# The eighth chunk's softmax beside the seventh chunk, and the sampling table transposed in blocks of 128 positions

**Profiler page.** One profiled execution on the slowest core, in us unless ns is written; L12 is line 12 of the kernel. 1 busy time (PEld: TensorE's weight loads), 2 busy tenths in 40 slices (PEclk: granted clock), 3 DMA queues, 4 the chain that ended last, 5 costly groups with the idle time before them and its releaser, 6 DMA issues. The chain is left out here.

```text
span 5242.5 us, 80450 instructions
## 1 busy us (share of the span) xinstructions
PE 4870.6 (93%) x26816; PEld 2651.5 (51%) x26816; DVE 4392.3 (84%) x11212; ACT 2298.3 (44%) x5430; POOL 2282.8 (44%) x2311
## 2 busy tenths in 40 slices
PE   7879999999999999999999999899999999988888
PEld 4545554555545555455554555445554455544443
DVE  5847898788887889888897888978888788888998
ACT  2244444344443444434444344444444344444554
POOL 0004444344443444444444444534444344445776
PEclk9989999999999999999999999999999999999999
DMA  5437789778897787977888777887888877789998
GB/s 168 144 107 255 263 277 317 270 258 279 268 325 264 259 281 270 328 255 263 273 287 310 253 269 271 296 299 257 274 272 302 289 255 276 267 310 329 386 398 350
DMA packets 493125, 1451.51 MB, mean 277 GB/s; under 512 B 47396, under 2 KB 117420, under 8 KB 492460
## 3 DMA queue, kind: packets, MB, share of 16 engines
q0 software_dynamic: 331776, 1208.11, 66.6%
q1 hardware_dynamic: 160940, 238.27, 13.1%
HBM read 1309.60 MB, written 136.59 MB: 276 GB/s over the span
## 5 line engine op out<-in xcount | busy, mean ns | idle before, releaser
L741 POOL DMA_INDIRECT G<-table,IDX x2304 | 2281.9, 990 | 2920.3 <-DVE V L1392 2163.1
L760 PE MATMUL ps<-VT,s_wconv 128*128 128x512 f32 x4608 | 2286.1, 620 | 32.3 <-DVE R L1176 32.3
L1392 DVE SCALAR_TENSOR_TENSOR V<-G,WT,V 128x256 f32<-128x256 f32 x4608 | 2020.6, 479 | 123.3 <-DVE V L1392 4.1
L1120 ACT ACTIVATE VT<-ps 128x512 f32<-128x512 f32 x1152 | 686.4, 596 | 2361.6 <-PE ps L966 2360.6
L760 PEld LDWEIGHTS ps<-VT,s_wconv 128*128 128x128 f32 x4608 | 826.3, 194 | 852.5 <-issue 819.3
L1385 DVE SCALAR_TENSOR_TENSOR V<-G,WT 128x256 f32<-128x256 f32 x2304 | 1007.9, 478 | 109.2 <-ACT G L1109 54.4
L966 PEld LDWEIGHTS ps<-s_ident,V 128*128 128x128 f32 x4608 | 570.6, 143 | 777.5 <-issue 772.6
L1109 ACT ACTIVATE G<-G,WT 128x256 f32<-128x256 f32 x1850 | 840.1, 499 | 106.3 <-DMA G<-table,IDX 105.3
L1140 DVE TENSOR_TENSOR E<-ps,s_band 128x512 f32<-128x512 f32 x1024 | 647.7, 682 | 282.3 <-PE ps L822 215.2
L966 PE MATMUL ps<-s_ident,V 128*128 128x128 f32 x4608 | 708.1, 277 | 95.6 <-DVE V L1392 93.0
L798 PE MATMUL ps<-XN,s_wqk 128*128 128x512 f32 x1024 | 484.6, 602 | 22.9 <-ACT XN L1022 22.4
(11 more groups left out here) (101 smaller groups left out, 2729.1 us busy)
## 6 DMA issues: line engine op xcount, KB each, us to landing
table<-E SPq DMA_DIRECT2D x384, 176.0 KB
G<-table,IDX POOLq DMA_INDIRECT x2304, 6.2
X<-in_x SPq DMA_DIRECT2D x64, 512.0 KB, 7.5
x<-X SPq DMA_DIRECT2D x64, 512.0 KB, 6.8
R<-x SPq DMA_DIRECT2D x64, 512.0 KB
out<-R SPq DMA_DIRECT2D x64, 512.0 KB
G<-in_x SPq DMA_DIRECT2D x56, 512.0 KB, 4.0
s_wconv<-in_wconv SPq DMA_DIRECT2D x1, 2304.0 KB, 8.9
```

What stands on the lines that cost most here:

```text
L741: e.indirect_dma_start(G[a % NG][:, :], None, T[b % 2], bass.IndirectOffsetOnAxis(ap=IDX[:, col:col + 1], axis=0)).then_inc(d_g[a % NG], 16)
L760: mm = e.matmul(CV[oh][:, :], s_wconv[:, h, t, oh * P:(oh + 1) * P], VT[U % 2][:, h, :], start=(t == 0 and h == 0), stop=(t == 8 and h == 1))
L1120: e.activation(VT[U % 2][:, :, 2 * P * pair:2 * P * (pair + 1)], BK[banks.place[use]][:, :].rearrange("p (h n) -> p h n", h=2), ACT.Copy). ...
L1392: e.scalar_tensor_tensor(vt[:, :], gt[:, q * C:(q + 1) * C], WT[:, col, q:q + 1], vt[:, :], ALU.mult, ALU.add).then_inc(lerp[q - 1], 1)
```

**Timings so far.**

- time, median of 3 executions: 5242.19 us (5242.18 to 5245.3)
- profiled execution: 5244.37 us, span 5242.5 us
- TensorE matmul (PE) busy: 4870.6 us, 93% of the span
- TensorE weight load (PEld) busy: 2651.5 us, 51%
- VectorE (DVE) busy: 4392.3 us, 84%
- ScalarE (ACT) busy: 2298.3 us, 44%
- GpSimd (POOL) busy: 2282.8 us, 44%
- mean granted TensorE clock: 0.979

**Task.**

```python
x = x + layer0(group_norm(x))
x = x + layer1(group_norm(x))

# layer0: 3x3 neighbourhood attention, 4 heads of 64 channels
qkv = einsum('oc,bchw->bohw', w_qkv, x); q, k, v = split(qkv, 3)
logits = einsum('bhdl,bhdkl->bhkl', q, patches3x3(k))        # 9 logits per pixel and head
attn   = softmax(logits, axis=2)
kernel = w_kg @ qkv + b_kg                                    # 9 more weights per pixel and head
out    = w_proj @ (alpha * (kernel . patches3x3(v)) + beta * (attn . patches3x3(v)))

# layer1: modulated deformable 3x3 convolution
om = conv3x3(x, w_off) + b_off                                # 18 offsets, 9 masks per pixel
v  = bilinear samples of x at (base + offset), times sigmoid(mask)   # 9 taps, 256 channels
out = einsum('bckhw,ock->bohw', v, w)
```

**Modification.** It has two parts.

- `mix` loses its softmax steps to a new stream, `soften`. For the chunks 0 to 6 they run at the same place as before. For chunk 7 they follow that chunk's scores in `last_scores`, beside chunk 6's `mix`; `mix` of chunk 7 begins with two empty steps. Chunk 7's 22 empty steps between its softmax steps (3, 3, 10, 3, 3) become 5, all after `soft.mix`.
- `table_blocks` cuts the image's 4224 table positions into 33 blocks of 128, and gives each chunk those that end within its rows: 4, 4, 4, 5, 4, 4, 4, 4. Before, each chunk had 6 blocks of 88. With two channel halves a block takes two TensorE transposes: 66 for an image where there were 96. Two blocks share a PSUM bank, one ScalarE copy (17 for an image, 24 before) and two DMA issues (34, 48 before). The bytes written are the same.

```diff
@@ -131,15 +131,27 @@
         yield from hop(TURN)
         yield ("lt", b, c)
 
-    def mix(b, c):
-
-
-        alone = HOP if c == NCH - 1 else 0
+    def soften(b, c):
+
+
         if c == 0:
             yield from hop(CHAIN)
         for kind in ("soft.max", "soft.exp", "soft.mix", "soft.turn", "soft.out"):
             yield (kind, b, c)
-            yield from hop(CHAIN if kind == "soft.mix" and c in (0, NCH - 2) else 2 * CHAIN if kind == "soft.mix" and alone else alone)
+            yield from hop(CHAIN if kind == "soft.mix" and c in (0, NCH - 2, NCH - 1) else 0)
+
+    def last_scores(b, c):
+
+        yield from scores(b, c)
+        yield IDLE
+        yield from soften(b, c)
+
+    def mix(b, c):
+        alone = HOP if c == NCH - 1 else 0
+        if c < NCH - 1:
+            yield from soften(b, c)
+        else:
+            yield from hop(2)
         while c > 0 and (b, c - 1) not in have_x1:
             yield IDLE
         for hp in range(2):
@@ -188,7 +200,7 @@
             if c + 2 < NCH:
                 now.append(qkv(b, c + 2))
             if c + 1 < NCH:
-                now.append(scores(b, c + 1))
+                now.append(scores(b, c + 1) if c + 1 < NCH - 1 else last_scores(b, c + 1))
             if c > 0:
                 now.append(project(b, c - 1))
             if b == 0 and c + 1 < NB:
@@ -334,18 +346,18 @@
         elif kind == "proj.end":
             banks.give(("pj", g, 1))
         elif kind == "tp":
-            for i in range(3):
+            for i in range(len(table_blocks(s[2]))):
                 banks.take(("tp", g, i))
         elif kind == "om":
             if s[3] == 0:
-                for i in range(3):
+                for i in range(len(table_blocks(s[2]))):
                     banks.give(("tp", g, i))
-                for n in range(2):
-                    prods.take(("tt", g, n))
+                    if i % 2 == 0:
+                        prods.take(("tt", g, i // 2))
                 banks.take(("om", g))
         elif kind == "om.out":
             banks.give(("om", g))
-            for n in range(2):
+            for n in range((len(table_blocks(s[2])) + 1) // 2):
                 prods.give(("tt", g, n))
         elif kind == "ot":
             banks.take(("ot", g))
@@ -400,6 +412,13 @@
 
 FOR_TAPS = {ODD: (2, 8, 2), EVEN: (0, 8, 6)}
 BY_TILE = {OWN: (0, 4, 10), BORDER: (8, 4, -6)}
+
+
+def table_blocks(c):
+
+    last = lambda n: min((RO * (n + 1) + 1) * EW, H * EW) // P
+    lo, hi = last(c - 1) if c > 0 else 0, last(c)
+    return [list(range(k, min(k + 2, hi))) for k in range(lo, hi, 2)]
 
 
 def runs(g):
@@ -606,13 +625,15 @@
 
         def need_rows(e, k, g):
 
-            n = sum(2 - key[2] for key, v in prods.place.items() if v == k and key[0] == "tt" and key[1] <= g)
+            n = sum(len(table_blocks(key[1] % NCH)[2 * key[2]:2 * key[2] + 2])
+                    for key, v in prods.place.items() if v == k and key[0] == "tt" and key[1] <= g)
             if n > 0:
                 e.wait_ge(d_t[k], 32 * n)
 
         def rows_of(g, i):
 
-            return E[prods.place["tt", g, i // 2]][0:88, CH * (i % 2):CH * (i % 2 + 1)]
+            n = len(table_blocks(g % NCH)[i])
+            return E[prods.place["tt", g, i // 2]][:, CH * (i % 2):CH * (i % 2) + C * n]
 
         def norm_parts(j, b):
 
@@ -689,12 +710,12 @@
                     g = b * NCH + c
                     if b > 1:
                         e.wait_ge(lerp[2], 2 * PAIRS * (b - 1))
-                    for i in range(3):
+                    for i, blocks in enumerate(table_blocks(c)):
                         e.wait_ge(*freed(("tp", g, i)))
                         k = prods.place["tt", g, i // 2]
                         for half in range(2):
-                            pos = (RO * c + 1 - half) * EW + 176 * i
-                            dst = T[b % 2][pos:pos + 176, half * C:(half + 1) * C].rearrange("(a p) c -> p a c", p=88)
+                            pos = (1 - half) * EW + P * blocks[0]
+                            dst = T[b % 2][pos:pos + P * len(blocks), half * C:(half + 1) * C].rearrange("(a p) c -> p a c", p=P)
                             e.dma_start(dst, rows_of(g, i).rearrange("p (a c) -> p a c", c=C)).then_inc(d_t[k], 16)
                 elif kind in ("turn", "conv.end"):
                     b, m = s[1], s[2] if kind == "turn" else PAIRS
@@ -909,14 +930,15 @@
                     e.wait_ge(fill, g + 1)
                     e.wait_ge(edge, edges_by(b, c))
                     flat = kv_view(g)[:, :, :, :].rearrange("p h r w -> p h (r w)")
-                    for i in range(3):
+                    for i, blocks in enumerate(table_blocks(c)):
                         use = ("tp", g, i)
                         need_bank(e, use)
-                        for a in range(2):
+                        for a, block in enumerate(blocks):
                             for h in range(2):
-                                pos = EW + 88 * (2 * i + a)
-                                mm = e.transpose(BK[banks.place[use]][0:88, (2 * a + h) * P:(2 * a + h + 1) * P],
-                                                 flat[:, h, pos:pos + 88], s_ident[:, :])
+
+                                pos = P * block - (RO * c - 1) * EW
+                                mm = e.transpose(BK[banks.place[use]][:, (2 * a + h) * P:(2 * a + h + 1) * P],
+                                                 flat[:, h, pos:pos + P], s_ident[:, :])
                         mm.then_inc(filled(use)[0], 1)
                 elif kind == "om":
                     b, c, jj = s[1:]
@@ -1077,11 +1099,11 @@
                 elif kind == "om" and s[3] == 0:
                     b, c = s[1:3]
                     g = b * NCH + c
-                    for i in range(3):
+                    for i, blocks in enumerate(table_blocks(c)):
                         use = ("tp", g, i)
                         e.wait_ge(*filled(use))
                         need_prod(e, ("tt", g, i // 2))
-                        e.activation(rows_of(g, i), BK[banks.place[use]][0:88, :], ACT.Copy).then_inc(freed(use)[0], 1)
+                        e.activation(rows_of(g, i), BK[banks.place[use]][:, 0:C * len(blocks)], ACT.Copy).then_inc(freed(use)[0], 1)
                 elif kind == "om.out":
                     b, c = s[1:]
                     g = b * NCH + c
```

**Estimate beforehand.** The prediction took TensorE's matmul queue to bound the kernel. Table 22, softmax in woven fronts 10, first image 4 and fewer empty steps 2 sum to 38 us less, so 5204 us, range 5178 to 5234 us.

**Effect.** Change in run time: -1.7%.

The changed kernel takes 5153.36 us (median of 8 runs, 5151.11 to 5154.48); the kernel before, run beside it, 5243.62 us (8 runs, 5239.3 to 5245.49). The ratio is 0.9828, 95% interval 0.9817 to 0.9839: 90 us faster, over twice the forecast.

What follows compares the result with a forecast made beforehand.

Steps and rivals of the forecast that it cites:

- TensorE bounds the kernel: Where both parts act, TensorE busy in 93% of the span: its saved work counts nearly in full, ScalarE's 33 us as nothing.
- Table, 22 us: Table transposes on TensorE: 528 instead of 768, at 126 to 154 ns each, 16 to 30 us less, say 22.
- Softmax, 10 us in the woven fronts: Seven woven fronts: TensorE's waits for copied softmax weights and the chain's end gone, 20 us, some returning at chunk seven; 10 counted.
- Fewer empty steps, 2 us: TensorE's 42.8 us wait for the bilinear sums, where the front gives too little: fewer empty steps take back 2 us.
- First image, 4 us: First image's front: the same two softmax waits of TensorE, 4.6 and 1.8 us, counted as 4 us gained.
- The way to the other side: Chunk 7's chain queues on VectorE, holding TensorE 4 us more per image; wide loads eat table's gain: 5255 us; slower 0.04.

**Why the prediction was right in direction and wrong in size.**

The forecast was 5204 us (5178 to 5234). Measured were 5153.4 against 5243.6 us before, 90 us instead of 38.

**Main cause of the outcome.** Two things add up. The larger: an empty step does no work and only sets the pace at which one image's front (layer 0 and the offset phase) is dealt out between the steps of the other image's sampling. Dropping 9 of 260 such steps per image moved the front's steps to other places between the sampling's steps, and in the second norm and the offset phase, which gave 12 of the 13 us gained in the period read, TensorE then waits less and keeps its clock. The changed kernel with the old 260 empty steps, the softmax chain still in its new place, took 5209.2 us, 56 us more. That it is the places and not the number is shown by two runs: with 266 empty steps per image, 6 more than the kernel before, it took 5153.4 us, and with 255, 5 fewer than before, 5262.8 us. The smaller: 240 fewer transposes on TensorE. With as many of them done twice, the changed kernel took 5192.1 us, about 40 us more. Apart, the two parts of the change gave 45 us (softmax) and 29.5 us (table).

**"TensorE bounds the kernel, so work taken off it comes off the time; ScalarE's does not."** Right. With the 56 ScalarE copies given back the kernel took 5150.1 us, no more than without; with the 240 transposes given back, 5192.1 us.

**Table, 22 us.** The direct term was right: 96.9 us of transposes became 71.2 us, 25.7 us within the 16 to 30 named. What was missed is the clock. The 240 transposes given back cost 32 us of their own and another 14 us in the 4608 unchanged convolution matmuls (2248.3 to 2262.0 us), as the mean granted clock went from 0.984 to 0.980. Alone the table part gave 29.5 us, on top of the softmax part some 40 us.

**Softmax, 10 us in the woven fronts, by taking two waits as gone.** This step failed, in mechanism. One of the two waits, TensorE's for the end of the softmax chain on VectorE (4.8 us in six fronts), was laid to the eighth chunk because it comes once per image. In the period read (one image's sampling beside the next one's front) it belongs to the third chunk, so moving the eighth chunk's chain could not take it away, and it stayed (5.4 us):

```profile
2438.34 0.40 PE L858 MATMUL ps<-s_idb,CB 128*128 128x128 bf16 x4 [0.80 <-DVE CB L1285]
```

The other, for ScalarE's copy of the softmax weights (12.9 us), did stand at the eighth chunk and did go. But its going was worth nothing by itself: with 260 empty steps the chain's new place removed it, TensorE was idle 11 us less and busy 12 us longer, and the time was the same. With 251 empty steps it is absent with the chain in either place, and with 266 and the chain in the new place it is 12.9 us again, now at the seventh chunk. The wait of the selections (the matmuls that spread the softmax weights) for VectorE's products grew from 27.3 to 43.4 us, also with the number of empty steps rather than with the chain: it is 39.7 us with the old place and 251 empty steps, 23.2 us with the new place and 260. Layer 0 as a whole was 1 us shorter per period. With 260 empty steps, moving the chain beside the seventh chunk was worth nothing measurable: 5209.2 us, as with the table part alone. With 251, the chain back in its old place gave 5172.9 us, so that there the place was worth 20 us. TensorE's wait for the bilinear sums is 14 us longer there (56.1 against 41.9 us) and the mean granted clock lower (0.981 against 0.984). Whether that comes from hidden latency or again from the places of layer 0's steps, no run separates.

**Fewer empty steps, 2 us.** This is the term that was mis-sized, and the main one: 2 us forecast, 56 us measured. It was read as TensorE's wait for the bilinear sums (42.8 us before, 41.9 us after: unchanged). The effect was elsewhere. The transpose of the offset map waited 41.5 us for ScalarE's copy before and 21.5 us after, since a `turn` of the sampling (a pair's convolution and transposes of samples, on TensorE) now stands between the copy and the transpose in five chunks of eight instead of one. The norm's matmuls waited 16.7 us for VectorE before and 5.0 us after. And the norm, the offset phase and what follows ran at granted clocks of 1.00 where they had 0.91, 0.99 and 0.96 in the period shown. Of the 56 us, 41 us are busy time of TensorE for the same work and not the waits themselves. The lower mean clock (0.979 against 0.984) would account for some 27 us of them, an estimate from the two means; for the rest no row gives a cause.

**First image, 4 us.** The waits named (4.6 and 1.8 us) shrank to 0 and 1.0 us. The first image's front ended sooner by the difference of the first gathers, 391.3 against 383.0 us: 8 us, table included.

**The way to the other side (5255 us: the chain holds TensorE 4 us more per image, wide weight loads eat the table's gain).** It did not come. Its figure does not follow from its terms: 4 us in each of seven woven fronts with no gain from the table would be 5270 us. A 128-position transpose costs 135 ns and not 154, and the selections' longer wait (16 us over six fronts) came for the most part with the number of empty steps and not with the chain's place. But a kernel of 5263 us does lie close by, 4 empty steps per image away, for a reason that the prediction did not have.

**What stays open.** Which of the places matter most. Between the two kernels that lie 109 us apart (255 and 266 empty steps), TensorE's busy time for the same work differs by 37 us (4860.9 against 4824.2 us, mean clocks 0.975 and 0.981) and its idle time by 74 us. All its waits over six fronts differ by 65 us (207 against 142), the offset map's by 35 us of these (50.4 against 15.6). And the kernels with 255 and 260 empty steps have the offset map's wait equally often, 42 times, and still lie 54 us apart. No run moved the map's copy against the sampling's `turn` alone, so that wait's own price is argued from the timeline and not isolated.

**What to carry to other kernels.**

Where a static list of steps weaves two streams into in-order queues, adding or removing a step, even an empty one, moves the steps of one stream against those of the other. Before crediting such a change to what it moved on purpose, list which pairs of dependent steps far behind it gained or lost a step between them; and time it at two or three neighbouring numbers of empty steps, since one number alone can show the fall of the steps and not the idea. On a bounding TensorE, work removed can be worth more than its own duration if the granted clock is below full: here 240 transposes of 32 us were worth about 40 us. And before a wait that comes once per image is laid to one chunk, look up in the timeline which chunk it stands at.

**What the runs showed of the hardware.**

- TensorE's granted clock was lower where there were more small gaps, in one period looked at. With waits of 1.2 us on average, one in each of seven chunks, the offset phase ran at 0.97 (255 empty steps); with three such waits of 0.9 us (266) at 1.00. The kernel before, with seven waits of 1.0 us, had 0.99 there. Over the whole run the 4608 equal convolution matmuls took 2248.3 us in the changed kernel, at a mean clock of 0.984, and 2286.1 us in the kernel before, at 0.979.
- The clock also moved with the work at nearly equal waits. With the changed kernel's list of steps, the profiled executions had a mean of 0.984 and 0.985 with 528 table transposes (as changed, and with the ScalarE copies given back), and 0.980 and 0.981 with 768 (done twice, and in blocks of 88). All of TensorE's waits from 600 to 4400 us came to 159 to 160 us in each of the four.
- In the table's sequences a float32 transpose of 128 positions occupies TensorE for 135 ns and one of 88 positions for 126 ns; the record of one is 279 and 277 ns long. So a full block of 128 cost 9 ns more than one of 88. The samples' transposes, of the same shape but in sequences of four, occupy 153 ns each (703.7 us over 4608; four take 0.60 us in the timeline). The Trainium skill, page "TensorE: Matmul & The Clock Gate", section "Part 4: PE-mode transpose", gives about 275 ns for a 128x128 transpose in one kernel's context, next to a figure for bf16 alone; here it is float32, and the length of a record agrees, and what one costs a busy TensorE is about half of that.
- Doing 56 more ScalarE copies of about 590 ns (33 us in all) moved the time by nothing that can be measured, with ScalarE at 45%, though a copy of the same length that stood late in its queue went with waits of TensorE, 1.0 us on average (41.5 us in 42 times in the kernel before).
